# Local attention in an adaLN block: the maximum pass from bf16 copies, and weighing in one go per tile

### What is the reference?

```python
def _layer(x, wqkv, qs, ksc, wo, lg, lb, w1, b1, w2, b2):
    h = shift_token(x)
    q, k, v = jnp.split(h @ wqkv, 3, axis=-1)
    q, k, v = (to_heads(q), to_heads(k), to_heads(v))      # 8 heads of 64
    q = l2norm(q) * qs
    k = l2norm(k) * ksc
    q, k = rotary_xpos(q, k)
    o = local_attention(q, k, v)                           # windows of 64, keys of own and previous window
    x = x + o.transpose(0, 2, 1, 3).reshape(b, n, INNER) @ wo
    ...                                                    # layer norm, gelu-gated feed-forward
# in local_attention
sim = jnp.einsum('bhwid,bhwjd->bhwij', bq, bk)
sim = jnp.where(mask, -jnp.finfo(sim.dtype).max, sim)
attn = jax.nn.softmax(sim, axis=-1)
out = jnp.einsum('bhwij,bhwjd->bhwid', attn, bv)
```

### What was edited?

ScalarE writes bf16 copies of the turned queries and keys, each ahead of the fp32 eviction of the same bank; the products of the maximum pass read the copies and wait for them alone, and the second pass waits for the fp32 tensors. The two halves of a tile's weighing become one stage. The two tables are given anew in full.

```diff
@@ fills at the start of the kernel, on GpSimd
-            fills += [(part, 0.0) for part in (g.kT[:, :, :, 0:WIN], g.kT[:, :, :, WIN + NQ:], g.v_cross[WIN:P, 0, :, 0:LD],
+            fills += [(part, 0.0) for part in (g.kT[:, :, :, 0:WIN], g.kT[:, :, :, WIN + NQ:], g.kT_low[:, :, :, 0:WIN], g.kT_low[:, :, :, WIN + NQ:], g.v_cross[WIN:P, 0, :, 0:LD],
@@ tables
-HALF_STAGES = ("maximum", "diagonal", "shift", "exp", "weigh", "divide")
+HALF_STAGES = ("maximum", "diagonal", "shift", "exp", "divide")
...
-    qT=(10.74, 15.17, 25.44, 29.99, 39.76, 58.18, 64.90, 75.21, 82.66, 93.24),
-    qT_out=(11.44, 15.83, 27.53, 31.59, 46.53, 60.31, 65.62, 77.17, 83.31, 94.73),
-    kT=(11.44, 16.47, 26.32, 30.44, 40.45, 58.62, 65.35, 80.44, 83.10, 93.48),
-    kT_out=(12.10, 17.13, 27.04, 31.09, 46.82, 59.81, 66.28, 81.21, 84.31, 93.94),
-    maxima=(12.80, 18.26, 28.56, 33.50, 47.61, 61.79, 67.99, 83.81, 86.14, 96.40),
-    score=(13.96, 19.42, 31.36, 34.66, 51.25, 66.82, 69.15, 84.97, 87.30, 99.43),
...
+    qT=(10.74, 14.17, 25.47, 32.94, 38.25, 59.77, 65.82, 77.32, 83.92, 93.37),
+    qT_low=(12.50, 14.83, 27.57, 38.81, 39.31, 60.43, 67.92, 78.06, 84.58, 94.31),
+    qT_out=(13.00, 15.33, 28.07, 40.60, 41.10, 64.03, 72.39, 78.56, 85.08, 95.19),
+    kT=(11.34, 17.06, 26.36, 38.50, 47.40, 60.22, 66.26, 77.76, 86.14, 93.61),
+    kT_low=(12.00, 17.72, 27.07, 39.61, 48.80, 60.93, 66.92, 79.06, 86.79, 94.60),
+    kT_out=(13.49, 18.22, 29.87, 40.10, 49.10, 62.74, 67.42, 79.56, 87.29, 94.89),
+    maxima=(13.64, 18.42, 28.62, 40.48, 49.89, 62.28, 68.99, 80.37, 87.88, 95.52),
+    score=(15.17, 20.08, 30.72, 41.40, 52.15, 67.74, 74.92, 86.63, 88.89, 100.49),
...
-    weigh=((20.64, 21.15), (23.49, 24.00), (35.87, 36.38), (43.39, 43.90), (53.65, 54.15), (75.76, 76.77), (76.27, 77.28), (91.16, 91.67),
-           (92.18, 92.68), (102.05, 102.56)),
+    weigh=(21.86, 23.42, 33.59, 44.93, 54.69, 73.31, 78.76, 91.33, 93.91, 103.27),
...
@@ local_layers, tensors and semaphores
+        qT_low, kT_low = sb("qT_low", [P, 2, PAIRS, TL], BF16), g.kT_low
+        lowered = [sem(f"lowered_{i}") for i in "qk"]
@@ TensorE
             def maxima(t):
 
-                for name in ("qT", "kT"):
-                    use[name, t.n].wait_read(pe)
+                for i in range(2):
+                    pe.wait_ge(lowered[i], t.n + 1)
...
-                            mm = pe.matmul(out(r, b)[:, p, :], qT[half[r], t.two, p, b], kT[half[r], t.l, p, keys], start=False, stop=(p == PAIRS - 1))
+                            mm = pe.matmul(out(r, b)[:, p, :], qT_low[half[r], t.two, p, b], kT_low[half[r], t.l, p, keys], start=False, stop=(p == PAIRS - 1))
...
             def score(t):
 
+                for name in ("qT", "kT"):
+                    use[name, t.n].wait_read(pe)
...
-            def weigh(t, i):
-                bank = use["weigh", t.n, i]
-                if i == 0:
-                    for r in range(2):
-                        use["score", t.n, r].wait_read(pe)
-                    use["v", t.n].wait_read(pe)
-                    pe.wait_ge(v_moved, 16 * (t.n + 1))
-                    wait(pe, v_passed, 16 * t.moved)
-                bank.wait_free(pe)
-                for n in range(LH // 2):
...
+            def weigh(t):
+                for r in range(2):
+                    use["score", t.n, r].wait_read(pe)
+                use["v", t.n].wait_read(pe)
+                pe.wait_ge(v_moved, 16 * (t.n + 1))
+                wait(pe, v_passed, 16 * t.moved)
+                for i in range(2):
+                    bank = use["weigh", t.n, i]
+                    bank.wait_free(pe)
+                    for n in range(LH // 2):
...
+                    mm.then_inc(bank.full, 1)
@@ ScalarE
+            def qT_low_out(t):
+                bank = use["qT", t.n]
+                bank.wait_full(act)
+                if t.n >= 2:
+                    for r in range(2):
+                        use["maxima", t.n - 2, r].wait_full(act)
+                act.activation(qT_low[:, t.two, :, 0:t.w], bank.data[:, :].rearrange("p (c n) -> p c n", c=PAIRS)[:, :, 0:t.w], ACT.Identity).then_inc(lowered[0], 1)
+
+            def kT_low_out(t):
+                bank = use["kT", t.n]
+                bank.wait_full(act)
+                act.activation(kT_low[:, t.l, :, WIN + t.own.start:WIN + t.own.stop], bank.data[:, :].rearrange("p (c n) -> p c n", c=PAIRS)[:, :, 0:t.w],
+                               ACT.Identity).then_inc(lowered[1], 1)
```

More of the change, by code:

```diff
@@ L968 @@
 SHARE_STAGES = ("up", "gelu", "hidden")
-HALF_STAGES = ("maximum", "diagonal", "shift", "exp", "weigh", "divide")
+HALF_STAGES = ("maximum", "diagonal", "shift", "exp", "divide")
 LOCAL_AT = dict(
-    norm=(0.00, 0.67, 1.47, 1.68, 1.88),
+    norm=(0.00, 0.67, 0.88, 1.47, 1.68),
     modulate=(0.00, 1.02, 1.93, 2.85, 3.76),
[L974 to L995, removed]
-    qT=(10.74, 15.17, 25.44, 29.99, 39.76, 58.18, 64.90, 75.21, 82.66, 93.24),
-    qT_out=(11.44, 15.83, 27.53, 31.59, 46.53, 60.31, 65.62, 77.17, 83.31, 94.73),
-    kT=(11.44, 16.47, 26.32, 30.44, 40.45, 58.62, 65.35, 80.44, 83.10, 93.48),
-    kT_out=(12.10, 17.13, 27.04, 31.09, 46.82, 59.81, 66.28, 81.21, 84.31, 93.94),
-    maxima=(12.80, 18.26, 28.56, 33.50, 47.61, 61.79, 67.99, 83.81, 86.14, 96.40),
-    score=(13.96, 19.42, 31.36, 34.66, 51.25, 66.82, 69.15, 84.97, 87.30, 99.43),
[L1002 to L1009, removed]
-    weigh=((20.64, 21.15), (23.49, 24.00), (35.87, 36.38), (43.39, 43.90), (53.65, 54.15), (75.76, 76.77), (76.27, 77.28), (91.16, 91.67),
-           (92.18, 92.68), (102.05, 102.56)),
[L1012 to L1034, removed]
@@ L1036 @@
-LOCAL_BANK = dict(
[L1037 to L1052, removed]
+    load=(0.93, 3.32, 7.91, 41.13, 62.81, 78.65),
@@ new lines @@
+    load_out=(1.26, 4.04, 8.63, 41.57, 63.25, 80.06),
+    load_shift=(1.26, 3.93, 9.46, 42.39, 63.25, 79.68),
+    q=(1.60, 4.47, 7.05, 9.88, 11.78, 42.92, 48.09, 63.92, 69.95, 80.90),
+    k=(2.46, 5.33, 8.08, 12.65, 17.51, 46.54, 50.75, 64.84, 70.81, 82.20),
+    v=(3.54, 6.19, 8.94, 19.16, 29.37, 53.78, 58.91, 66.71, 72.04, 83.06),
+    q_out=(2.68, 5.54, 8.13, 11.44, 24.61, 44.71, 51.25, 65.17, 71.03, 81.97),
+    rot_q=(4.88, 9.86, 16.25, 25.74, 32.93, 52.65, 60.12, 68.71, 72.07, 82.62),
@@ new lines @@
+    sum_q=(3.32, 7.63, 15.04, 21.14, 31.51, 47.25, 56.32, 65.82, 73.39, 83.94),
+    add_q=(6.34, 11.32, 21.18, 27.20, 34.39, 54.11, 61.58, 72.12, 75.79, 84.08),
+    scale_q=(9.00, 12.65, 23.33, 29.75, 35.72, 57.58, 63.93, 74.67, 79.82, 91.76),
+    k_out=(3.54, 7.02, 10.95, 15.83, 25.11, 47.62, 51.83, 65.91, 71.89, 83.28),
+    rot_k=(6.31, 11.80, 13.12, 17.72, 27.06, 48.87, 53.97, 66.57, 77.74, 85.67),
+    sum_k=(4.27, 8.86, 20.33, 21.75, 32.11, 48.27, 58.01, 67.89, 74.00, 84.55),
+    add_k=(7.77, 13.77, 17.62, 32.19, 43.24, 50.33, 58.70, 68.03, 80.94, 87.13),
@@ new lines @@
+    scale_k=(10.12, 15.84, 24.45, 36.84, 44.57, 56.46, 62.81, 71.00, 82.27, 90.64),
+    floor=(6.19, 9.74, 21.02, 22.45, 32.81, 52.14, 58.71, 68.59, 74.69, 85.24),
+    rnorm=(6.54, 9.97, 21.25, 24.13, 34.16, 54.75, 59.91, 69.32, 76.59, 85.58),
+    newton=(8.24, 11.18, 22.57, 28.99, 34.77, 55.70, 61.44, 70.24, 79.06, 87.20),
+    v_out=(6.04, 7.52, 10.45, 23.63, 30.45, 55.23, 63.53, 68.82, 76.09, 86.06),
+    move=(6.69, 8.69, 11.10, 24.28, 31.10, 55.88, 64.18, 69.47, 76.74, 86.71),
+    pass_on=(7.39, 9.39, 24.98, 26.98, 31.11, 56.58, 70.17, 77.44, 80.53, 86.72),
@@ new lines @@
+    score=(15.17, 20.08, 30.72, 41.40, 52.15, 67.74, 74.92, 86.63, 88.89, 100.49),
+    maximum=((14.44, 15.65), (19.11, 19.72), (29.95, 30.56), (41.18, 41.78), (50.58, 51.53), (64.34, 65.20), (70.86, 71.47),
+             (81.08, 81.68), (88.57, 89.18), (96.23, 96.83)),
+    diagonal=((15.18, 16.96), (19.86, 20.52), (30.87, 31.53), (41.93, 42.59), (51.56, 52.28), (65.09, 65.95), (73.35, 74.01),
+              (85.31, 85.97), (89.32, 89.98), (96.98, 98.53)),
+    shift=((16.47, 18.95), (21.37, 21.59), (32.01, 32.29), (42.70, 43.78), (53.11, 53.23), (69.52, 69.73), (76.22, 76.44), (88.41, 90.19),
+           (90.84, 91.06), (101.68, 101.80)),
@@ new lines @@
+    exp=((16.91, 19.38), (21.81, 22.30), (32.45, 32.94), (43.13, 44.21), (53.45, 53.74), (69.95, 70.45), (77.07, 77.57), (88.84, 90.62),
+         (91.28, 91.77), (102.01, 102.59)),
+    weigh=(21.86, 23.42, 33.59, 44.93, 54.69, 73.31, 78.76, 91.33, 93.91, 103.27),
+    divide=((23.19, 23.73), (24.41, 25.19), (35.39, 35.93), (45.93, 46.71), (56.92, 57.47), (75.67, 76.21), (79.83, 80.53), (92.32, 93.10),
+            (94.90, 95.68), (104.64, 105.18)),
+    oT=(25.03, 25.91, 37.81, 47.65, 61.99, 78.20, 81.76, 96.05, 96.49, 106.64),
@@ new lines @@
+    oT_out=(25.69, 26.57, 41.85, 48.30, 62.44, 80.18, 82.47, 96.71, 97.20, 107.10),
+    proj=(26.80, 27.68, 44.00, 48.95, 63.03, 84.37, 85.25, 98.67, 99.56, 107.80),
+    x_out=(28.37, 28.78, 45.10, 50.19, 64.13, 85.47, 86.99, 99.77, 100.66, 108.91),
```

(73 more changed lines are left out.)

### Where does the old version spend its time?

How to read it: one execution, slowest core, us unless ns; L and a number is a source line. 1 busy time by engine, 2 the same in 40 slices (tenths; PEclk the granted TensorE clock), 3 DMA queues, 4 the chain that set the end, 5 groups by cost and what they waited for, 6 DMA issues and landing times. The chain is left out here.

```text
span 281.3 us, 7732 instructions; the slowest of 8 cores (274.4 to 281.3 us)
## 1 busy us (share of the span) xinstructions
PE 262.1 (93%) x3025; PEld 178.8 (64%) x3025; DVE 194.8 (69%) x465; ACT 142.7 (51%) x301; POOL 149.6 (53%) x161
## 2 busy tenths in 40 slices
PE   5499959999999999999989999999999999999993
PEld 4477737545445465455843777895567868877792
DVE  2344694869899898951779989966658979633441
ACT  1436211766485484665035465763536595465262
POOL 8000570497999886997047876641434674824010
PEclk9999995899999999999999999999999999999996
DMA  4789100000000000000001201100011000200000
GB/s 97 189 248 341 59 0 0 2 1 2 3 0 2 2 2 1 3 2 2 0 2 28 70 2 41 42 2 0 3 38 40 3 14 7 61 21 0 3 20 24
DMA packets 4690, 9.72 MB, mean 35 GB/s; under 512 B 651, under 2 KB 2479, under 8 KB 4399
## 3 DMA queue, kind: packets, MB, share of 16 engines
q1 hardware_dynamic: 4655, 9.24, 12.0%
HBM read 6.54 MB, written 0.30 MB: 24 GB/s over the span
## 5 line engine op out<-in xcount | busy, mean ns | idle before, releaser
L799 DVE TENSOR_REDUCE max_part<-bank_m 116x1 f32<-116x512 f32 x80 | 52.6, 687 | 8.8 <-PE bank_m L630 8.3
L766 ACT ACTIVATE probs<-bank_s 128x464 f32<-128x464 f32 x80 | 41.6, 557 | 14.5 <-PE bank_s L659 9.3
L957 POOL TENSOR_TENSOR sums<-sums,probs 128x580 f32<-128x580 f32 x28 | 39.6, 1415 | 4.4 <-ACT probs L766 1.0
L1568 POOL TENSOR_TENSOR local_rot<-local_rot,local_rot_sin 128x512 f32<-128x512 f32 (+1 forms) x20 | 25.3, 1270 | 26.7 <-DVE local_rot_sin L1461 26.6
L630 PE MATMUL bank_m<-k,q 128*116 128x512 f16 x80 | 33.1, 419 | 3.5 <-DVE max_part L799 3.0
L957 POOL TENSOR_TENSOR sums<-probs 128x580 f32<-128x580 f32 x16 | 22.6, 1413 | 17.9 <-ACT probs L766 16.8
L658 PE MATMUL bank_s<-q,k 128*128 128x116 f16 (+1 forms) x128 | 31.9, 294 | 0.0
L1194 PE MATMUL bank<-ffn,rows_hT 128*128 128x512 f32 (+1 forms) x60 | 30.4, 605 | 1.5 <-DVE rows_hT L1447 1.0
L659 PE MATMUL bank_s<-q,k 128*128 128x116 f16 (+1 forms) x128 | 31.9, 291 | 0.0
L669 PE MATMUL bank_o<-probs,val 128*32 128x145 f32 x512 | 25.6, 295 | 0.0
L1575 POOL TENSOR_TENSOR local_rot<-local_rot,local_rinv 128x512 f32<-128x512 f32 (+1 forms) x20 | 20.5, 1042 | 7.6 <-DVE local_rinv L1482 7.1
(11 more groups left out here) (192 smaller groups left out, 563.9 us busy)
## 6 DMA issues: line engine op xcount, KB each, us to landing
ffn<-in_ffn SPq DMA_DIRECT2D x2, 1668.0 KB, 15.9
v_cross<-v_own SPq DMA_DIRECT2D x18, 130.0 KB, 2.3
mla_vo<-in_mla_vo SPq DMA_DIRECT2D x1, 644.0 KB, 7.1
rope<-in_rope SPq DMA_DIRECT2D x1, 640.0 KB, 18.4
early<-in_early SPq DMA_DIRECT2D x1, 321.5 KB, 5.5
mla_qk<-in_mla_qk SPq DMA_DIRECT2D x1, 260.0 KB, 9.1
x<-in_x_own SPq DMA_DIRECT2D x1, 256.0 KB
wmod<-in_wmod SPq DMA_DIRECT2D x1, 256.0 KB, 5.6
```

The costliest lines, as they stand in the source:

```text
L766: act.activation(out, of, ACT.Exp).then_inc(exp_done, 1)
L799: dve.tensor_reduce(max_part[0:T, u % 2, t, j:j + 1], bank_m[(u * MAXIMA + i) % NMB][0:T, :], AX.X, ALU.max, negate=True).then_inc(max_fre ...
L957: pool.tensor_tensor(sums[:, u % 2, n, :], before, probs[:, t, :], ALU.add).then_inc(sum_step, 1)
L1568: pool.tensor_tensor(both, both, flat(rot_sin[0:t.w, t.two, i]), ALU.add).then_inc(added[i], 1)
```

### How long did it take before?

| what | value |
|---|---|
| time, median of 3 | 282.5 us |
| profiled execution: time, and span of its slowest core (core 4) | 283.35 us, 281.3 us |
| spans of the 8 cores | 274.4 to 281.3 us |
| mean granted clock of TensorE, by core | 0.955 to 0.980 of full speed |
| TensorE busy, share of the span | 262.1 us, 93% |
| VectorE busy | 194.8 us, 69% |
| ScalarE busy | 142.7 us, 51% |
| GpSimd busy | 149.6 us, 53% |
| TensorE busy with the maximum pass's products (L1224), 155 to 281 us | 14.05 us, 320 records |
| TensorE busy with the weighing (L1269), 155 to 281 us | 16.39 us, 320 records |
| TensorE's waits that the trace names, 150 to 282 us | 4.2 us in 5 waits, 2.7 of them for `hid` |

### Did it help?

New time over old: 0.9833, so faster.

The kernel after takes 278.06 us (median of 4 runs, 277.78 to 278.4) against 282.78 us for the kernel before on the same chip. The ratio is 0.9833, with a 95% interval of 0.9809 to 0.9857: 4.7 us faster.

A forecast was written before the change was run, and what follows sets the result against it. The prediction took TensorE to bound the kernel where the change acts. It saved 4.4 us in full tiles and 2.8 us in small ones, 7.2 us, less 2.2 us for waits: 282.5 - 5 = 277.5 us, between 273 and 283.

The forecast's parts named there:

- TensorE bounds the stretch: 215 to 240 us: TensorE busy 24.36 of 25 us, ScalarE 15.95; only the last 20 us are a chain of latencies.
- A full tile's products fall from 0.87 to 0.3 us, 0.55 us saved: Maximum pass, eight full tiles: 32 fp32 records (0.87 us) become sixteen bf16 products (0.3 us), saving 4.4 us in all.
- A tile of 68 rows falls from 2.8 to 1.4 us: Maximum pass, two tiles of 68 rows: 32 records at 87 ns become sixteen at that pace, saving 2.8 us together.
- Together 7.2 us: TensorE's work saved in the maximum pass over eight full tiles and two of 68 rows: 7.2 us.
- Twenty more evictions mostly fit into ScalarE's idle time: ScalarE: 20 added evictions at 557 ns, 11 us, mostly fit, with 9 us idle in a stretch of 25.
- Weighing in one go is worth nothing: Weighing of a tile: one go removes no product and division doesn't start later, so it counts zero.
- 2.2 us are lost, as some of the freed time turns into waits: All engines: 2.2 us taken off the 7.2 us saved, for waits from the reordered list and newly dealt banks.
- The way to the other side: TensorE waits at ScalarE's queue in most tiles, 8 to 9 us against 7.2 saved: about 284 us; slower chance 0.19.

### Why was the prediction right, and which step of it missed?

The measured outcome is 278.06 against 282.78 us, and its main cause is the time of TensorE in the products of the maximum pass. With the low tensors made fp32 and nothing else changed, the kernel took 285.2 us, 1.0099 of the time before where the kernel after takes 0.9833 of it, and TensorE's stretch between the first maximum pass and the last weighing was 7.4 us longer (104.14 against 96.76 us). The forecast was 277.5 us, between 273 and 283. Its steps:

- **TensorE bounds the stretch.** Right. Between the start of the first maximum pass and the last weighing, TensorE was busy for 100.94 of 102.45 us before and for 93.98 of 96.76 us after, and the last 20.8 us were as long as before.
- **A full tile's products fall from 0.87 to 0.3 us, 0.55 us saved.** The time was near, 0.33 us, but the saving was too small: 0.65 us. The 0.87 us were read where another group on quarters of the array follows. With such a group behind them the bf16 products take 0.22 us (measured with the old order), which is the pace of the mask products that served as the scale. In the new order a group on the whole array follows, and fp32 takes 0.98 us there where bf16 takes 0.33 us.
- **A tile of 68 rows falls from 2.8 to 1.4 us.** Right: from 2.7 to 1.28 us.
- **Together 7.2 us.** Right in size, in part by luck. With fp32 in both low tensors the products held TensorE for 13.55 us, with bf16 for 6.20 us, which is 7.35 us. Eight full tiles at 0.65 us and two small ones at 1.44 us are 8.1 us; 0.7 us of them turned into a wait for rows that VectorE writes. In the old order it was 5.8 us (12.68 to 6.9, with what the group behind the products waits for counted in).
- **Twenty more evictions mostly fit into ScalarE's idle time.** Right for the kernel after: with them left out it took 277.5 us, within the interval, and the stretch was 96.74 against 96.76 us long. It was not seen to hold in general. With the copies and the bf16 products put into the old order the gain was 3.0 us, and TensorE was idle for 4.2 us where it had been for 1.5 us; 1.8 us of its waits there were for ScalarE, 0.6 of them for the fp32 eviction of turned queries, whose bank the maximum pass takes over.
- **Weighing in one go is worth nothing.** No run made it alone. The old table already has the two halves of a tile next to each other on TensorE in eight of the ten tiles; only those of tiles 5 and 6 are interleaved with one another, so there is almost nothing to change. That is a stronger reason than the one given, that each half signals its own bank.
- **2.2 us are lost, as some of the freed time turns into waits.** This is the step that missed. Only 0.7 us of the freed time turned into a wait, and the 7.35 us are already without it. What was lost beside that is there when nothing is freed: the new tables with fp32 products and without copies took 1.0078 of the time before, 2.2 us more. That this is the very number taken off is luck.
- **The way to the other side**, TensorE standing at ScalarE's longer queue in most tiles and a time of 284 us, did not happen: no wait of TensorE that the trace of the kernel after names is for a copy or for an eviction of turned queries or keys.

The new order and the copies have to be taken together. The bf16 products and their copies in the old order took 279.59 us, the same with the new order 278.06 us. So the new order costs 2.2 us alone and is worth about 1.7 us beside the copies (ratios 0.9894 and 0.9833).

What stays open is which of the moved stages cost the 2.2 us. The pieces are known: turning 1.8 us more, weighing 1.0 us and maximum pass 0.8 us more, projections 1.2 us less, 0.9 of it because one of them stands ahead of the stretch. Part of the cause can be read from the traces: TensorE goes over between quarters, halves and the whole array 49 times in the stretch instead of 36, about 1.2 us by the estimate of 0.09 to 0.10 us each. The rest is in short waits. But no run moved one stage back.

### What carries over to other kernels?

Where one engine is busy for 98% of a stretch, read the price of a group from its start to the start of the next, not from its mean: 16 products with a mean of 216 ns each held TensorE for 0.33 us together. Compare such prices only with the same kind of group behind them: with a group on quarters of the array next the 16 products took 0.22 us, with one on the whole array 0.33 us. For the same reason it should pay to keep stages of one form side by side when a list is reordered, though no run tried that alone. A reordered list should be timed without the change that it was made for: here it cost 2.2 us alone and hid behind a gain of 7.4 us. And extra work on an engine that is half idle is free only where the list and the banks leave room for it: the same 20 evictions cost nothing in one order, and in the other TensorE stood 1.8 us for ScalarE (how much of that is owed to the copies no run shows).

### What did the runs show of the hardware?

TensorE's array works as a whole (128*128 in the rows), in halves (128*64) or in quarters (64*64), by the size of the weights. Going over from one form to another took about 0.1 us in the groups that can be compared. Sixteen bf16 products on quarters took 0.22 us with another group on quarters behind them (180.55 to 180.77 us in the old order) and 0.33 us with one on the whole array (163.27 to 163.60 us in the kernel after). Their fp32 form, 32 records, took 0.87 us (158.28 to 159.15 us in the kernel before) and 0.98 us (163.64 to 164.62 us with fp32 low tensors). With the change of form left out the fp32 products take about four times as long (0.87 against 0.22 us) as the bf16 ones, and a bf16 product with its own small weights takes 14 ns, as long as 128 columns of a long bf16 product (15 ns: 0.24 us for 4 x 512).

In the tiles of 68 rows the products have weights of 64 columns and of 4 columns, two of each in turn, and they took 85 ns a record in fp32 (2.72 us for 32) and 80 ns in bf16 (1.28 us for 16). The type hardly mattered, only the number of records. The weighing shows it too: 32 records took 1.09 us in a full tile and 3.73 us in one of 68 rows. The weight loads, of the kernel after, show nearly the same pace, 16 in 1.22 us (start us, length us; a row is named by the form of its first load):

```profile
194.50 0.08 PEld L1220 LDWEIGHTS bank<-mask 64*4 64x4 bf16 x2 [0.23 <-issue]
194.80 1.22 PEld L1225 LDWEIGHTS bank<-kT_low,local_qT_low 64*64 64x64 bf16 x16 [0.23 <-issue]
```

The Trainium skill, page "TensorEngine Tiling (Array Packing)", section "Key Properties", says that a change of the tiling mode drains TensorE. The trace agrees where groups on quarters and on the whole array meet, 0.33 against 0.22 us. If the 4-column weights are another mode too, their 80 to 85 ns a record against 27 ns (fp32) and 14 ns (bf16) in a full tile would be the same effect; no run here sorted the products by width, so that isn't shown.

The spans of the cores lie 5.7 to 6.9 us apart in each version, and that comes from ahead of the stretch: from the start of the first maximum pass to the end, the eight cores of any version agree within 0.8 us. In the kernel after, the first maximum pass starts at 158.41 us on core 2 and at 153.03 us on core 7, and from there to the end both take 117.6 us (276.0 - 158.41, 270.6 - 153.03). The granted clocks, 0.974 and 0.973, don't tell them apart.
